# Softmax attention: the output part of the preceding batch later and spread out, the projections of the next batch closer together in the order of work

### What is the reference?

```python
def _attention(x, wq, wk, wv, wo):
    q = (x @ wq).reshape(B, S, N_HEADS, HEAD_DIM).transpose(0, 2, 1, 3)
    k = (x @ wk).reshape(B, S, N_KV_HEADS, HEAD_DIM).transpose(0, 2, 1, 3)
    v = (x @ wv).reshape(B, S, N_KV_HEADS, HEAD_DIM).transpose(0, 2, 1, 3)
    ...
    q = q * cos + _rotate_half(q) * sin
    k = k * cos + _rotate_half(k) * sin
    ...
    scores = jnp.einsum('bhqd,bhkd->bhqk', q, k) / jnp.sqrt(jnp.float32(HEAD_DIM))
    scores = jnp.where(causal, scores, -jnp.inf)
    attn = jax.nn.softmax(scores, axis=-1)
    out = jnp.einsum('bhqk,bhkd->bhqd', attn, v)
    return out.transpose(0, 2, 1, 3).reshape(B, S, D) @ wo
```

### Which lines change?

In parts that still have row maxima to make, the eight halves of the "tail" move from slots 6 to 16 to slots 9 to 21; the last parts keep the old slots. The nine "front" units of two halves each, which began three slots apart, now begin two or three slots apart: units 1 and 2, 3 and 4, 6 and 7, 7 and 8 have no free slot between them. In a part with an "exp" the last half of "front" moves from slot 35 to slot 31. No operation is added or removed.

```diff
-        TAIL_AT = [6, 7, 9, 10, 12, 13, 15, 16]
+        TAIL_AT, LAST_TAIL_AT = [9, 10, 12, 13, 16, 17, 20, 21], [6, 7, 9, 10, 12, 13, 15, 16]
+        FRONT_AT = (0, 3, 5, 8, 10, 13, 16, 18, 20)
...
-            front_at = [rows_at[1] + 2 + 3 * n + k for n in range(NF) for k in range(2)]
+            front_at = [rows_at[1] + 2 + n + k for n in FRONT_AT for k in range(2)]
...
-                if t is not None and i in TAIL_AT:
-                    out.append(("tail", *divmod(TAIL_AT.index(i), 2)))
+                tail_at = TAIL_AT if m is not None else LAST_TAIL_AT
+                if t is not None and i in tail_at:
+                    out.append(("tail", *divmod(tail_at.index(i), 2)))
```

### What did one profiled run look like?

The page is one execution under the profiler, slowest core; times in us unless marked ns, Lnnn a source line. Parts: engine busy times, 40 slices in busy tenths (PEclk is TensorE's granted clock), DMA queues, the critical chain, the costliest instruction groups (busy, mean ns, idle before and its releaser), DMA issues. The chain is left out here.

```text
span 1590.3 us, 27645 instructions
## 1 busy us (share of the span) xinstructions
PE 1461.3 (92%) x10056; PEld 1171.7 (74%) x10056; DVE 874.7 (55%) x2198; ACT 621.9 (39%) x1282; POOL 430.9 (27%) x336
## 2 busy tenths in 40 slices
PE   4889999999998699899999999976999999999997
PEld 4566676676655578787787888865888888888886
DVE  4788777878751565655655546583333333333332
ACT  5135554554565143423334223211333333433332
POOL 3310011101001324524335333111333333333332
PEclk8899999999999799999999999978999999999999
DMA  4925425533720452534434312314822222222222
GB/s 137 230 56 108 89 60 96 109 63 59 186 82 14 127 185 89 149 94 141 127 100 143 99 61 60 80 67 147 274 38 41 34 41 36 39 37 38 41 34 27
DMA packets 97265, 144.64 MB, mean 91 GB/s; under 512 B 12288, under 2 KB 63488, under 8 KB 95856
## 3 DMA queue, kind: packets, MB, share of 16 engines
q1 hardware_dynamic: 77312, 109.06, 25.7%
q0 software_dynamic: 19824, 33.83, 11.0%
HBM read 82.91 MB, written 59.38 MB: 89 GB/s over the span
## 5 line engine op out<-in xcount | busy, mean ns | idle before, releaser
L1955 PE MATMUL ps<-W,xT 128*128 x1206 | 319.0, 400 | 1.1 <-DMA W<-w_scratch 1.1
L575 ACT ACTIVATE prob<-ps 128x512 f32<-128x512 f32 x320 | 188.2, 600 | 170.7 <-PE ps L497 167.2
L1955 PEld LDWEIGHTS ps<-W,xT 128*128 128x128 f32 x1206 | 214.3, 190 | 36.6 <-issue 1.7
L2051 DVE TENSOR_TENSOR h<-sl,ps 128x256 f32<-128x256 f32 x201 | 84.5, 421 | 277.5 <-ACT sl L2021 277.5
L1930 POOL DMA_INDIRECT out<-yo,qs x67 | 106.3, 1587 | 300.2 <-ACT yo L2033 285.5
L463 PE MATMUL ps<-kp,qs 128*128 128x512 f32 (+3 forms) x512 | 172.2, 388 | 8.5 <-DVE maxs L665 7.5
L2021 ACT ACTIVATE sl<-ps 128x256 f32<-128x256 f32 x201 | 77.0, 383 | 243.2 <-PE ps L1955 243.2
L665 DVE CUSTOM_DVE_ANT_0 ps<-ps,causal 128x512 f32<-128x512 f32 (+1 forms) x256 | 155.9, 639 | 24.1 <-PE ps L463 23.2
L463 PEld LDWEIGHTS ps<-kp,qs 128*128 128x128 f32 x512 | 92.1, 199 | 65.3 <-issue 24.6
L491 PE MATMUL ps<-qs,kp 128*128 128x512 f32 (+3 forms) x512 | 137.3, 333 | 1.4 <-DMA qs<-negT 1.4
L105 PE MATMUL ps<-W,hT 128*128 x402 | 129.7, 323 | 0.0
(11 more groups left out here) (248 smaller groups left out, 3225.9 us busy)
## 6 DMA issues: line engine op xcount, KB each, us to landing
W<-w_scratch SPq DMA_DIRECT2D x72, 256.0 KB, 6.0
qs<-qk_scratch SPq DMA_DIRECT2D x96, 128.0 KB
rt<-in_L_ffn_w SPq DMA_DIRECT2D x24, 384.0 KB, 4.2
w_scratch<-whi SPq DMA_DIRECT2D x24, 384.0 KB, 3.6
w_scratch<-wlo SPq DMA_DIRECT2D x24, 384.0 KB, 2.8
qk_scratch<-qk SPq DMA_DIRECT2D x16, 512.0 KB, 5.5
kp<-qk_scratch SPq DMA_DIRECT2D x96, 64.0 KB
x_sb<-in_L_attn_x POOLq DMA_DIRECT2D x8, 512.0 KB, 4.5
```

The source lines that it names most:

```text
L575: nc.scalar.activation(o, w, ACT.Exp, scale=HD ** -0.5).then_inc(exp_done, 1)
L1955: last = nc.tensor.matmul(ps[:, HB + s % 3, :], l, r, start=(n == 0), stop=(n == 5))
L2051: nc.vector.tensor_tensor(h32[s % 2], sl[s % 2], ps[:, HB + s % 3, 256:512], ALU.mult).then_inc(h_ready, 1)
```

### What were the times without the change?

| what | value |
|---|---|
| time, median of 3 runs | 1596.75 us (1594.95 to 1599.18) |
| the profiled execution: its time, its span | 1592.1 us, 1590.3 us |
| TensorE busy over the span | 1461.3 us (92%) |
| VectorE, ScalarE, GpSimd busy over the span | 55%, 39%, 27% |
| 200 to 300 us, in the softmax attention: TensorE, VectorE, ScalarE busy | 95.03, 77.78, 54.24 us |
| granted TensorE clock, 200 to 300 us | 1.00 |

### What was expected?

TensorE, busy 95 of 100 us, was taken to bound the parts; 2.5 - 0.65 - 0.4 = 1.45 us a part, times six 8.7 us, less some 2.5 us paid back, gave 1603 us, 8 times in 10 between 1590 and 1613 us.

### Faster or slower?

The kernel now needs 1.2% more time.

The kernel became slower: 1613.96 us (1610.65 to 1616.42, 6 runs) against 1595.45 us (1591.20 to 1599.18, 6 runs), a ratio of 1.0124 with a 95% interval of 1.0107 to 1.0141. That is 18.5 us, where the forecast's sum gave 6.2 us (8.7 less 2.5).

A forecast was written before the change was run, and what follows sets the result against it.

The forecast's parts named there:

- the forecast's sum: Net new waits of 1.45 us a part, times six 8.7 us, less some 2.5 us paid back by VectorE.
- hand-over of the bank: Between front units: ScalarE's copy and VectorE's subtraction take 1.6 us after unit 1's transposes, against 0.53 us of TensorE's work.
- Unit 6's wait: At front unit 6: its 0.6 us wait for the rotation shrinks by some 0.4 us behind a larger value product.
- new waits: Front units without a free slot: 0.9 us at 1-2 and 7-8, 0.5 at 6-7, 0.2 at 3-4; 2.5 us a part.
- what VectorE would pay back: VectorE, given rest by the new waits, returns some 2.5 us in total through fewer waits for maxima.
- The gain from the tail: At the start of a part, one VectorE subtraction of 0.68 us leaves the stretch VectorE bounds, saving 0.65 us a part.

### Why was the prediction wrong?

The main cause. A part is one pass through the ordered list, about 56 us. In it, the "front" (projection) units share one PSUM bank, and the change lets some of them follow one another without a free slot. TensorE must then wait until ScalarE has copied and VectorE has subtracted the unit before: the bank comes free about 1.7 us after the unit's transposes, and the list holds only about 0.5 us of other work beyond their end. One such pair alone (units 7 and 8) cost 8.3 us (1602.19 against 1593.92 us), three pairs with the front's old end 16.5 us (1610.47 us), the front's new slots alone 19.2 us (1613.14 us). With the three free slots put back into the changed kernel only 2.7 of its 18.5 us were left (1597.05 against 1594.32 us). That the front ends sooner, and that VectorE has more to do in fewer slots, is not the cause: with the front's old end most of the loss stayed, and at the single close pair VectorE itself was idle for 0.80 us, waiting for ScalarE's copy.

Right: the bottleneck, the mechanism and the direction. TensorE sets the pace in these parts, and its hand-over of the bank was the term that decided. Unit 6's wait for GpSimd's rotated values was to shrink by 0.4 us a part and shrank by about 0.5.

Wrong, and the step that failed: what the hand-overs cost. The forecast per part was 2.5 us for new waits, less 0.65 for the tail (the output projection, moved to later slots), 0.4 for unit 6's wait and 0.4 for what VectorE would pay back: 1.0 us. A part with both front and tail took 3.15 us more (59.40 against 56.25). The 2.1 us that were missing are made up so:

- Only idle time was counted. The same 409 matmuls showed 1.07 us more of recorded busy time (54.11 against 53.04 us) at an unchanged granted clock, which the forecast had put at nothing (0.26 of it comes with the tail's new slots alone); the idle time grew by 2.08 us. With one close pair a recorded wait of 1.19 us made the part 1.40 us longer: beside the idle time, the rows of TensorE's matmuls no longer overlap around the wait.
- The waits were larger, 2.95 us and not 2.5. Between units 1 and 2 it was 1.26 us, between 7 and 8 1.14, both put at 0.9; the forecast's own numbers, 1.6 us of hand-over less 0.53 of work, give 1.1. Between 6 and 7 it was 0.55, put at 0.5. Between 3 and 4 it was put at 0.2 and none is recorded, since half a tail unit stands there; with the front's new slots alone, where it doesn't, the wait is 0.69 us.
- VectorE, rested by the new waits, was to pay 2.5 us back over all parts through fewer waits for maxima. Nothing came back. In the stretch of five parts the two kinds of such waits went from 4.1 to 4.2 us, and a third kind of 2.2 us came with the tail's new slots; and with one close pair every exponential from slot 36 of the list's 48 on starts about 1.4 us later than before, to the end of the part.

The small rest, about 0.2 us, lies in the tail and in small waits. The gain from the tail was wrong too: one subtraction less in the stretch that VectorE bounds was to save 0.65 us a part. The tail's new slots alone gave 1593.35 against 1593.92 us (ratio 0.998 to 1.0023), and a part of 56.09 us instead of 56.25. At the start of the part the two waits ahead of the tail, 0.68 and 0.75 us, did vanish, but TensorE now waits 0.46 us for a maximum there and 0.37 us longer for the normalised rows. The part ran up to 2.3 us ahead by slot 15, but the tail's work came due in slots 16 to 21 and took nearly all of that back. Work moved out of one stretch must be charged where it lands.

What stays open: the last 2.7 us (ratio 1.0006 to 1.0029) with the three slots put back. Its parts take 56.6 us, or 57.2 where the clock dips, against 56.1 with the tail's new slots alone. TensorE still waits 0.47 us a part between units 6 and 7, where the slot put back holds no value product; between units 3 and 4, still close, no wait is recorded. No run took these two places apart, and the idle time of a part is the same as with the tail's new slots alone (2.8 us); the difference shows as recorded busy time.

### What carries over to other kernels?

When units share one buffer, compare the time of the whole hand-over, every engine in it and what stands ahead in each engine's own order, with the work that the ordered list puts between two units; here 1.7 us stood against 0.5 us, and one slot fewer cost 8.3 us. A free slot helps by the work that stands in it: one without a value product left a wait of 0.47 us. On the engine that sets the pace a new wait was lost in full and a little more (1.40 us for a recorded 1.19): do not count on an idle partner to give it back. A wait that vanishes from the list of waits is no gain until the work moved away has been charged to the slots that receive it.

### What did the hardware show unexpectedly?

With the tail moved away from the start of a part, TensorE's granted clock fell for some microseconds in single parts, though nearly identical parts ran through without it. Of five parts with both front and tail, two dip with the tail's new slots alone, one in the changed kernel and two with the three slots put back; in the trace before, and in the three other kernels with the tail's old slots, all five ran at a granted clock of 1.00. Views of stretches (start and end, length, then busy us and instructions of TensorE, its weight loads, VectorE, ScalarE and GpSimd, granted clock, DMA share, GB/s) of the kernel with the tail's new slots alone show a part without and one with the dip, the first 6.42 us of the part without and of another part with a dip, and that dip:

```profile
194.49:250.58 56.09, 53.30 (x409) 37.06 (x408) 44.20 (x134) 28.93 (x51) 5.94 (x6) 1.00 0.44 86
...
363.42:420.16 56.74, 54.68 (x409) 38.32 (x408) 44.19 (x134) 29.00 (x51) 5.14 (x5) 0.97 0.41 76
...
194.49:200.91 6.42, 5.91 (x48) 2.81 (x47) 6.16 (x26) 0.58 (x1) 1.24 (x1) 1.00 0.47 78
250.58:257.00 6.42, 5.90 (x48) 2.81 (x47) 6.16 (x26) 0.58 (x1) 1.24 (x1) 1.00 0.48 79
258.50:262.50 4.00, 3.88 (x19) 3.37 (x20) 3.96 (x15) 2.35 (x4) 0.79 (x1) 0.57 1.07 123
```

From 258.5 to 262.5 us the granted clock was 0.57 on average, that is, mostly at the lower of its two levels (1.2 and 2.4 GHz). Ahead of it, VectorE was busy for 6.16 of 6.42 us and TensorE's weight loads for 2.81, the stretch in which TensorE waits for VectorE. But the part without a dip began with the same numbers, and in the trace before TensorE was even a little less busy there:

```profile
192.54:198.96 6.42, 5.72 (x47) 2.62 (x46) 6.16 (x26) 0.58 (x1) 1.24 (x1) 1.00 0.47 78
```

So this stretch by itself does not explain the dip. The part with the dip took 0.65 us longer. The changed kernel has one such part (60.06 instead of 59.40 us), so this is a small share of the loss. The Trainium skill, page "TensorE: Matmul & The Clock Gate", section "What's actually happening", says that a monitor of TensorE's activity gates its clock between these two levels; the trace agrees as far as the average of 0.57 lies between them. Why one part dips and the next does not, no run here shows.

The stretch before the first part also differs from profile to profile: its negT came at 82.49 us before, at 83.98 after, and at 87.85 with the three slots put back, with nothing in that stretch changed. The lengths of the parts with both repeat to within 0.05 us where the clock is steady (one exception: a part of 56.63 us among those of 56.09 with the tail's new slots alone, in which TensorE waits 0.87 us for a transfer), and told the kernels apart better than spans did.
